# Reordering three units of a fused scan kernel, with the norms' roots as a power on GpSimd

## The chip, the cores and the metric

The kernel runs on one Trainium2 chip, on all 8 of its cores; each core computes one of the 8 batch elements and exchanges nothing with the others. The metric is device time in microseconds (us) of the slowest core. The engines of a core are TensorE (PE), VectorE (DVE), ScalarE (ACT), GpSimd (POOL) and SyncE (SP, which here only issues DMAs).

## The reference

Per batch element, in fp32: a token mixer over 1024 image tokens of width 64, joined with 512 text tokens to 1536 tokens; a layer norm and a two-way selective scan with a residual; another layer norm, and a feed-forward network on the 767 tokens with the largest router weight.

```
h = where(y >= 0, y, a * y),  y = ((gamma * (q k^T)) v) Wo + bo      # 1024 image tokens
h = concat(h, txt)                                                   # 1536 tokens
x = layernorm(h)
for each direction:                       # forward and flipped
    n = x * rsqrt(mean(x*x) + eps) * w
    xc = silu(conv4(n Wx)),  z = n Wz
    dt, B, C = split(xc Wp);  delta = softplus(dt Wd + b)
    s[t] = exp(delta A) * s[t-1] + delta B xc    # 128 channels x 16 states
    out += ((sum_n C s) + D xc) * silu(z) @ Wout
h = h + x + out
x = layernorm(h);  w = x wr + br;  sel = top 767 of w
h = h + x;  h[sel] += w[sel] * (gelu(x[sel] W1 + b1) W2 + b2)
```

## The kernel before

The 1536 tokens are three chunks of 512 (0 and 1 are image, 2 is text). Direction and chunk make six units, `UNITS = [(1,2),(0,0),(0,1),(1,1),(0,2),(1,0)]` as (direction, chunk), with unit numbers `u` 0 to 5. A unit has 8 pairs `j` of state tiles; `J = 8u + j` numbers all 48 pairs. Each state tile is 128 partitions (8 channels by 16 states) by 512 steps. For each pair:

- PE spreads delta and delta*x from 32 rows to 128 partitions (`spread_delta`, `spread_du`, two fp32 matmuls each; the two kinds use different row groups of the array and run at once when they are issued interleaved).
- ACT turns the spread delta into decays in PSUM (`decays`, L604, two instructions).
- DVE multiplies the spread delta*x by B (`products`, L1334) and scans (`scans`, L1377, two instructions). For pairs 4 and 7 of units 0 to 4, and pair 4 of unit 5, the product is POOL's (`drive_product`, L415), fed by a DMA.
- POOL multiplies the states by C (`c_product`, L400), and PE adds the result into the unit's output bank (`sums`, two `add_state`; an even pair uses two column groups and an odd pair the other two, so an even and an odd one overlap).

Around the pairs a unit has `conv_z`, `conv_x`, `raw_delta`, `b_rows`, `c_rows` and `skip` on PE; `session` (a load of the silu table, silu, a load back), `raw`, `softplus` and the copies on ACT; `finish_delta` and `delta_x` on POOL; `gate` (L1386) on DVE and `project` on PE when its sums are complete. `keep_clock` and `keep_side` are matmuls on zeros that only keep PE busy.

All order is written out by hand: each engine has one program, and semaphores tie them together. An engine that waits holds up everything behind it in its own program. DVE's program for pair J is `products(J+1)`, `scans(J)`; PE's is the spreads of J+2 and J+3, then sums of J-2 and J-1 at even J; ACT's is `decays(J+2)` and the unit's other pieces, and around the last two units some of those pieces stand ahead of the decays.

Every layer norm needs 1/sqrt of a variance. ACT computes Ln and then Exp with scale -0.5 (`root`, L533 and L535; `root3`, L630 and L632), and DVE refines the result with four small instructions (`newton`, L1256 to L1259). The first norm of the text chunk is `norm` on DVE; those of the image chunks are ACT's `mean_and_squares`, `variance` and `middle`, and DVE's `image_norm`. The last norm is `norm3(m, ...)` for the chunks in the order 1, 2, 0 (m = 0, 1, 2): for m = 0 and 1 ACT sums while it copies the residual out (`copy_out`, `mean_and_squares3`, `middle3`), after units 3 and 4; for m = 2 DVE does all, after unit 5. Then DVE compares every router weight with all others (`compare`, L1468 and L1473), PE counts the ranks, and the feed-forward (`hidden`, `ffn_out`, `turn_out`) runs beside that on PE and ACT.

Of the kernel before, what the change touches and what calls it, by code (L numbers as in the profile page):

```python
# [19 lines left out]
P = 128  # L20
# [22 lines left out]
HID_BANKS = [(0, 1), (2, 4), (0, 1)]  # L43
# [27 lines left out]
def build(nc, T, out):  # L71
    with ExitStack() as ctx:
# [48 lines left out]
        slope_neg = sb("slope_neg", [P, 1])  # L121

# [4 lines left out]
        stat = sb("stat", [P, NC, 15, TC])  # L127
        S1, MEAN, VAR, VE, LOG, R0, NW, RSTD, SLOPE, MIDDLE = 0, 1, 2, 3, 5, 7, 9, 11, 13, 14
# [32 lines left out]
        stat3 = sb("stat3", [P, 12, NT])  # L161
        WT, Q, DOT = 4, 6, 8
# [14 lines left out]
        a_exp = sem("a_exponential")  # L177
# [10 lines left out]
        ln_log, ln_exp = sem("norm_log"), sem("norm_exp")  # L188
# [17 lines left out]
        n3_log, n3_exp = sem("norm3_log"), sem("norm3_exp")  # L206
# [93 lines left out]
        LN_STEPS, N3_STEPS, SUMS = 14, 15, 5  # L300
        IMAGE_LN_STEPS = 6
# [17 lines left out]
        LAST_OUT = bank[5]  # L319
# [37 lines left out]
        def _(pool):  # L357
            g_ = nc.gpsimd
            g_.memset(x_pair[:, :], 0.0)
# [17 lines left out]

            def c_product(u, j):
# [38 lines left out]

            pool.wait_ge(ssm_in, 16)
# [8 lines left out]
            for u in range(NU):  # L427
                for j in range(PAIRS):
                    if pair(u, j) < NU * PAIRS - 1:
# [5 lines left out]
                    if j == (4 if u == 1 else 3) and 0 < u < NU - 1:  # L435
                        finish_delta(u + 1)
# [8 lines left out]
            for m, c in enumerate(FINAL_ORDER):  # L445
                pool.wait_ge(n3, n3_at(m, N3_STEPS))
                g_.tensor_tensor(x_sum[:, tiles(c), :], resid[:, tiles(c), :], xl[:, tiles(c), :], ALU.add).then_inc(x_summed, 1)
# [5 lines left out]
        def _(act):  # L453
# [6 lines left out]
            nc.scalar.preload_act_table_set("natural_log_exp_and_others")  # L460
# [64 lines left out]

            def root(c):

                n = chunk_ready(c) - 1
                if n == 0:
                    act.wait_ge(ln, ln_at(0, 7))  # L530
                else:
                    act.wait_ge(ve_done, c + 1)
# [1126 lines left out]
```

## Time and profile before

| what | value |
|---|---|
| runs | 250.60, 250.72, 251.02 us, median 250.72 |
| the profiled execution, its own time | 250.25 us |
| its span on the slowest core (core 5) | 248.5 us |
| the other cores' spans | 245.0 to 248.3 us |
| busy on core 5: PE, DVE, ACT, POOL | 227.6, 213.2, 146.0, 154.9 us |

The span runs from the first to the last instruction of a core; the 1.75 us between it and the execution's time lie outside the profile. The profile's page shows core 5. Matmuls are pipelined and their ends modelled, so a busy PE need not be PE at its peak. In the rows below, the number behind "idle before" is how long the engine stood still, and behind the arrow is what ended that; "issue" is a wait that the profile can't name. A matmul in fp32 leaves two records.

### The profile page before, as it was taken

The page shows a single profiled execution, that of the slowest core. Times are in us where ns is not written, and L with a number is a line of the kernel's source. Part 1 is how long each engine was busy: PE and PEld are TensorE (multiplying, and loading weights), DVE is VectorE, ACT ScalarE, POOL GpSimd, SP SyncE. Part 2 cuts the span into 40 slices and gives each one's busy share as a digit, 9 for nine tenths or more (in the row PEclk, how much of TensorE's full clock was granted, in tenths as well). Part 3 has the DMA queues.
Part 4 walks back from the last instruction along what each step waited for, and adds up shares of the span by engine and source line. Part 5 has one row for each costly group of instructions (what it writes and reads, how often), then busy time and mean ns, then how long its engine had stood idle before and what let it go on. Part 6 is the DMA issues. An engine that isn't in the chain of part 4 may idle for free.

```text
span 248.5 us, 3324 instructions; the slowest of 8 cores (245.0 to 248.5 us)
## 1 busy us (share of the span) xinstructions
PE 227.6 (92%) x979; PEld 86.7 (35%) x979; DVE 213.2 (86%) x290; ACT 146.0 (59%) x301; POOL 154.9 (62%) x85
## 2 busy tenths in 40 slices
PE   6998898898999998999999999999979998978880
PEld 2632342224332334233433334433422262224450
DVE  2759889989592996999999999999997669999993
ACT  2395245895776665589456974398652249223650
POOL 3110352565913999989998999989983872580101
PEclk9999999999799999999999999999995579999995
DMA  6569643000444002443044403442141000000002
GB/s 141 187 193 313 191 65 50 12 0 10 48 56 48 9 3 25 49 57 43 4 48 57 48 16 35 48 57 32 20 48 16 3 0 0 1 1 3 0 0 63
DMA packets 7448, 12.43 MB, mean 50 GB/s; under 512 B 1956, under 2 KB 2212, under 8 KB 7432
## 3 DMA queue, kind: packets, MB, share of 16 engines
q1 hardware_dynamic: 6992, 11.24, 27.2%
q10 hardware_dynamic: 440, 1.00, 1.3%
q8 instruction: 8, 0.13, 0.2%
q14 instruction: 8, 0.07, 0.1%
HBM read 6.07 MB, written 0.39 MB: 26 GB/s over the span
## 4 chain that ended last, share of the span: by engine, by line
PE 71%; DVE 15%; issue 6%; ACT 4%; DMA 2%; DVEq 0%
PE psum L787 70%; DVE states L1377 3%; DVE states L1473 3%; DVE states L1334 3%; DMA front<-in_first 2%; ACT psum L604 2%; DVE states L1468 2%; PE psum L833 1%; ACT x_sq L482 1%; DVE x_sq L1437 1%; DVE x_rms L1563 0%; ACT resid L482 0%; DVE du L1353 0%; DVE x_rms L1315 0%; DVE stat L1436 0%
## 5 line engine op out<-in xcount | busy, mean ns | idle before, releaser
L604 ACT ACTIVATE psum<-psum,a_neg 128x512 f32<-128x512 f32 x96 | 59.8, 657 | 40.8 <-PE psum L787 40.5
L787 PE MATMUL psum<-delta,pick 32*128 32x512 f32 x192 | 68.6, 660 | 0.0
L400 POOL TENSOR_TENSOR front<-gamma,c_all 128x1024 f32<-128x1024 f32 x24 | 56.3, 2361 | 13.6 <-PE psum L787 9.4
L400 POOL TENSOR_TENSOR front<-states,c_all 128x1024 f32<-128x1024 f32 x19 | 44.5, 2355 | 21.1 <-DVE x_mid L1442 6.6
L787 PE MATMUL psum<-du,pick 32*128 32x512 f32 x148 | 50.4, 658 | 3.6 <-DVE states L1334 2.3
L1334 DVE TENSOR_TENSOR states<-psum,b_all 128x1024 f32<-128x1024 f32 x37 | 44.7, 1209 | 8.9 <-issue 7.9
L1377 DVE TENSOR_TENSOR_SCAN states<-psum,states 128x512 f32<-128x512 f32 x38 | 46.0, 1248 | 0.7 <-ACT psum L604 0.5
L787 PEld LDWEIGHTS psum<-delta,pick 32*128 32x128 f32 x192 | 21.7, 189 | 33.7 <-issue 31.1
L1377 DVE TENSOR_TENSOR_SCAN gamma<-psum,gamma,states 128x512 f32<-128x512 f32 x24 | 29.2, 1264 | 0.6 <-ACT psum L604 0.5
L787 PE MATMUL psum<-front,ssm_weights 128*32 128x512 f32 x176 | 27.1, 624 | 0.7 <-POOL front L409 0.7
L415 POOL TENSOR_TENSOR u_drive<-u_drive,b_all 128x1024 f32<-128x1024 f32 x11 | 25.9, 2354 | 0.0
L400 POOL TENSOR_TENSOR gamma<-states,c_all 128x1024 f32<-128x1024 f32 x4 | 9.4, 2359 | 26.2 <-DVE states L1377 18.8
L787 PEld LDWEIGHTS psum<-du,pick 32*128 32x128 f32 x148 | 17.8, 192 | 13.1 <-issue 10.3
L787 PE MATMUL psum<-zeros 128*128 128x512 f32 x34 | 19.7, 661 | 0.0
L787 PE MATMUL psum<-front 64*128 64x512 f32 (+2 forms) x56 | 14.5, 528 | 3.6 <-DVE states L1334 2.8
L787 PE MATMUL psum<-xc,bc_w 128*128 128x512 f32 x24 | 14.1, 671 | 0.4 <-ACT delta L578 0.4
L1377 DVE TENSOR_TENSOR_SCAN gamma<-psum,states 128x512 f32<-128x512 f32 x12 | 13.8, 1200 | 0.0
L1243 DVE TENSOR_TENSOR front<-gamma,psum 128x1024 f32<-128x1024 f32 x8 | 9.7, 1218 | 3.5 <-DMA gamma<-in_gamma_t 2.4
L787 PE MATMUL psum<-x_pair,tap_w 128*128 128x512 f32 x24 | 11.9, 618 | 0.2 <-ACT x_pair L542 0.2
L1473 DVE TENSOR_SCALAR_CACHE_REDUCE states<-x_pair,stat 128x1024 bf16<-128x1024 f32 (+7 forms) x14 | 11.5, 835 | 0.0
L787 PEld LDWEIGHTS psum<-front,ssm_weights 128*32 128x32 f32 x176 | 4.2, 109 | 19.1 <-issue 9.6
L1386 DVE TENSOR_TENSOR y_gate<-psum,sz 128x512 f32<-128x512 f32 x6 | 4.1, 691 | 7.4 <-PE psum L787 7.4
(158 smaller groups left out, 312.6 us busy)
## 6 DMA issues: line engine op xcount, KB each, us to landing
u_drive<-du SPq DMA_DIRECT2D x22, 256.0 KB
gamma<-in_gamma_t SPq DMA_DIRECT2D x8, 512.0 KB, 10.0
ssm_weights<-in_pack_ssm ACTq DMA_DIRECT2D x1, 708.0 KB, 9.2
front<-in_first SPq DMA_DIRECT2D x1, 504.0 KB, 5.6
ffn_weights<-in_pack_ffn SPq DMA_DIRECT2D x1, 360.0 KB, 12.0
out<-x_rms SPq DMA_DIRECT2D x1, 256.0 KB, 2.7
mix_weights<-in_pack_mix ACTq DMA_DIRECT2D x1, 128.5 KB, 8.3
resid<-in_txt ACTq DMA_DIRECT2D x1, 128.0 KB, 6.3
```

The lines of the kernel that those rows point to most:

```text
L400: g_.tensor_tensor(y_part(J), states_of(d, 2 * j, 2), c_all[:, u % 2, :].rearrange("p (o t) -> p o t", o=1).to_broadcast([P, 2, CH]), ALU. ...
L415: g_.tensor_tensor(o, o, b_all[:, u % 2, :].rearrange("p (o t) -> p o t", o=1).to_broadcast([P, 2, CH]), ALU.mult).then_inc(u_driven[slot], 1)
L482: last = a.activation(target[t], x[t], func, **{k: f[t] if k in ("bias", "accum_out") else f for k, f in kw.items()})
L604: a.activation(o[:, :], o[:, :], ACT.Exp, scale=a_neg[:, n:n + 1]).then_inc(decay_done, 1)
L787: return t_.matmul(o, lhsT, rhs, start=start, stop=stop, **kw)
L833: last = t_.transpose(bank[TURN_BANK[c]][:, q * P:(q + 1) * P], x_rms[:, c, q, :, :].rearrange("p a d -> p (a d)"), ident)
L1243: v.tensor_tensor(mixed[:, at, :], gamma[:, hh, s:s + 2, :], psum[:, b:b + 2, :], ALU.mult).then_inc(sc_mixed, 1)
L1334: v.tensor_tensor(drive[:, own(J) % 3, :, :], psum[:, DU_BANK:DU_BANK + 2, :], b_all[:, u % 2, :].rearrange("p (o t) -> p o t", o=1).to_br ...
L1377: v.tensor_tensor_scan(o[:, way], bank[DL_BANK + 2 * (J % 2) + i][:, way], driven, 0.0 if before is None else o[:, end:end + 1], ALU.mult, ...
L1386: v.tensor_tensor(y_gate[:, :], Y_BANK[:, :], sz[:, d, cols(c)], ALU.mult).then_inc(gated, 1)
L1468: last = v.scalar_tensor_tensor(hi[:, j * P:(j + 1) * P], w_row[:, j * P:(j + 1) * P], w, W["before"], ALU.is_le, ALU.mult, accum_out=row_ ...
L1473: last = v.tensor_scalar(hi[:, at], w_row[:, at], w, 0.0, ALU.is_le, ALU.add, accum_out=row_sum[:, slot, j:j + 1])
```

## The change

- The roots: `root`, `root3` and `newton` go. POOL raises variance + eps to the power -0.5 with one `tensor_tensor` (`roots`, `roots3`, 128x8 or 128x4 elements). ACT no longer needs its logarithm table for the first norm, starts with the silu table, and the exponential of `a_log` moves from the start to just ahead of the first decays, with the sign change that DVE did.
- `variance(0)` on ACT goes ahead of `decays(3)`; for m = 0 and 1 the variance of `norm3` is ACT's too, and `norm3` is one piece on DVE instead of two. POOL waits for the whole of `norm3(0)` and `norm3(1)` before the C products of pairs 39 and 44.
- Unit 1: on PE `skip(0)` goes behind `spread_du(9)`, the sums are spread over pairs 8 and 9, `raw_delta(2)` follows them, one `keep_clock` goes, `skip(1)` and DVE's `gate(0)` move from j = 1 to j = 3; `image_norm(1)` goes behind `products(10)`; on ACT the decays come first in every pair, so `session(2)` comes behind `decays(11)`.
- Units 4 and 5: on ACT `decays` comes first too, so `copy_out(3)` and `mean_and_squares3(0)` come behind `decays(39)` and `middle3(0)` behind `decays(40)`; on PE the sums of pairs 38 and 39 come around `spread_delta(42)`, ahead of `spread_du(43)`; `weight_rows(0)` moves from j = 1 to j = 2; a `keep_clock` and a `keep_side` go.
- The feed-forward of the chunks m = 0 and 1 starts sooner: `hidden(0)` on PE in pair 46, `hidden(1)` right behind `project(5)`, and the table of gelu is loaded right after the last decays. It uses other PSUM banks.

```
 ACT:
             for u in range(1, NU):
                 for j in range(PAIRS):
+                    if pair(u, j) + 2 < NU * PAIRS:
+                        decays(pair(u, j) + 2)
                     if (u, j) == (1, 1):
                         session(2)
-                    if (u, j) == (NU - 1, 5):
-                        root3(1)
                     if (u, j) == (NU - 2, 5):
                         copy_out(u - 1)
                         mean_and_squares3(0)
                     if (u, j) == (NU - 2, 6):
                         middle3(0)
-                    if pair(u, j) + 2 < NU * PAIRS:
-                        decays(pair(u, j) + 2)
-                    if (u, j) == (NU - 2, 7):
-                        root3(0)
...
+            nc.scalar.preload_act_table_set("gelu_apprx_tanh_and_others")
+            weight_row(1)
+            act.wait_ge(part_done, pair(NU - 2, PAIRS - 1) + 1)
+            hidden(0)
+            turned(1)
+            hidden(1)
             copy_out(NU - 1)
-            root3(2)
-            nc.scalar.preload_act_table_set("gelu_apprx_tanh_and_others")
-            hidden(0)
+            ffn_out(0)
             weight_row(2)
...
 POOL:
+            def roots(n):
+                c = NORM_ORDER[n]
+                if n == 0:
+                    pool.wait_ge(ln, ln_at(0, 7))
+                else:
+                    pool.wait_ge(ve_done, n)
+                g_.tensor_tensor(stat[:, c, RSTD:RSTD + 2, :], stat[:, c, VE:VE + 2, :], minus_half[:, :, :], ALU.pow).then_inc(rooted, 1)
...
                 if u == NU - 2 and j == 7:
-                    pool.wait_ge(n3, n3_at(0, 8))
-                if u == NU - 1 and j == 0:
                     pool.wait_ge(n3, n3_at(0, N3_STEPS))
                 if u == NU - 1 and j == 4:
-                    pool.wait_ge(n3, n3_at(1, 8))
-                if u == NU - 1 and j == 5:
                     pool.wait_ge(n3, n3_at(1, N3_STEPS))
...
+                    if (u, j) == (0, 2):
+                        roots(1)
+                    if (u, j) == (0, 6):
+                        roots(2)
+                    if (u, j) == (NU - 2, 7):
+                        roots3(0)
+                    if (u, j) == (NU - 1, 4):
+                        roots3(1)
                     if pair(u, j) < NU * PAIRS - 1:
                         c_product(u, j)
...
 PE:
                         turn(1)
                         sums(2)
+                        sums(3)
                         for i in range(2):
                             spread_du(J + 3, i)
+                        sums(4)
                         conv_x(2, SIDE)
-                        for k in range(3, 6):
-                            sums(k)
...
+                    elif J == PAIRS + 1:
+                        for i in range(2):
+                            spread_delta(J + 2, i)
+                        sums(5)
+                        sums(6)
+                        sums(7)
+                        raw_delta(2)
+                    elif (u, j) == (NU - 1, 0):
+                        sums(J - 2)
+                        for i in range(2):
+                            spread_delta(J + 2, i)
+                        sums(J - 1)
+                        for i in range(2):
+                            spread_du(J + 3, i)
...
 DVE:
+                if (u, j) == (1, 1):
+                    image_norm(1)
                 scans(J)
-                if (u, j) == (1, 0):
-                    image_norm(1)
-                if j == 1:
+                if j == (3 if u == 1 else 1):
                     gate(u - 1)
                 if u == NU - 2 and j == 7:
-                    norm3(0, BEFORE_ROOT)
-                if u == NU - 1 and j == 0:
-                    norm3(0, AFTER_ROOT)
+                    norm3(0)
                 if u == NU - 1 and j == 4:
-                    norm3(1, BEFORE_ROOT)
-                if u == NU - 1 and j == 5:
-                    norm3(1, AFTER_ROOT)
+                    norm3(1)
```

## Rows read from the trace of the kernel before

**Rows 1.** Span and mean granted clock of two cores

```profile
core 5: 248.5 us, clock 0.948
...
core 7: 245.0 us, clock 0.961
```

**Rows 2.** Core 5 by stages: start and end, length, then busy of PE, PEld, DVE, ACT, POOL

```profile
140.00:160.00 20.00, 20.00 (x93) 7.68 (x91) 20.00 (x18) 12.09 (x21) 20.00 (x11) 1.00 0.30 34
...
230.00:240.00 10.00, 9.29 (x61) 4.97 (x62) 10.00 (x34) 6.21 (x13) 0.73 (x1) 1.00 0.00 0
```

**Rows 3.** Core 2 in order of time, text norm: start, length, engine, line

```profile
9.16 0.17 DVE L1284 TENSOR_SCALAR stat<-stat 128x4 f32<-128x4 f32 x1
...
12.20 0.61 PE L833 MATMUL psum<-mix_weights,x_rms 128*128 128x128 f32 x4
```

**Rows 4.** POOL on core 5, groups of one shape: busy, mean ns

```profile
L400 POOL TENSOR_TENSOR front<-gamma,c_all 128x1024 f32<-128x1024 f32 x24 | 56.3, 2361 | 13.6 <-PE psum L787 9.4 <-DVE gamma L1377 3.1 <-DVE stat L1438 1.1
...
L447 POOL TENSOR_TENSOR x_rms<-resid,x_mid 128x256 f32<-128x256 f32 x3 | 2.2, 743 | 6.7 <-DVE x_mid L1442 6.7
```

**Rows 5.** Core 2 in order of time, first image norm

```profile
43.39 0.20 ACT L508 ACTIVATE stat<-stat 128x4 f32<-128x4 f32 x1
...
45.35 0.16 DVE L1256 TENSOR_TENSOR stat<-stat 128x8 f32<-128x8 f32 x1
...
46.16 0.69 DVE L1315 TENSOR_TENSOR x_rms<-x_mid,stat 128x512 f32<-128x512 f32 x1
```

**Rows 6.** Core 2 in order of time, unit 1

```profile
74.17 1.28 ACT L560 ACT_TABLE_LOAD   x1
74.34 1.98 PE L787 MATMUL psum<-x_pair,tap_w 128*128 128x512 f32 x4
...
79.09 0.69 DVE L1386 TENSOR_TENSOR y_gate<-psum,sz 128x512 f32<-128x512 f32 x1 [4.25 <-PE psum L787]
...
80.01 1.13 PE L787 MATMUL psum<-delta,pick 32*128 32x512 f32 x4
...
81.16 1.24 ACT L604 ACTIVATE psum<-psum,a_neg 128x512 f32<-128x512 f32 x2 [2.30 <-PE psum L787]
...
83.08 0.69 ACT L574 ACTIVATE soft<-psum,ssm_weights 128x512 f32<-128x512 f32 x1 [0.68 <-PE psum L787]
...
84.45 1.07 PE L787 MATMUL psum<-front,ssm_weights 128*32 128x512 f32 x8
...
95.34 0.69 PE L787 MATMUL psum<-delta,pick 32*128 32x512 f32 x1
...
96.69 1.23 DVE L1334 TENSOR_TENSOR states<-psum,b_all 128x1024 f32<-128x1024 f32 x1 [2.35 <-issue]
```

**Rows 7.** Core 2 in order of time, PE standing still ahead of unit 1

```profile
60.81 1.20 PE L787 MATMUL psum<-du,pick 32*128 32x512 f32 x4 [1.23 <-DVE du L1353]
```

**Rows 8.** Core 5, one stretch; third column from the end is the granted clock

```profile
62.00:64.00 2.00, 2.00 (x5) 0.95 (x4) 2.00 (x3) 1.92 (x11) 1.82 (x1) 0.60 0.45 46
```

**Rows 9.** Core 2 in order of time, units 4 and 5

```profile
178.97 1.21 ACT L604 ACTIVATE psum<-psum,a_neg 128x512 f32<-128x512 f32 x2
180.11 1.06 ACT L482 ACTIVATE x_mid<-resid,stat 128x64 f32<-128x64 f32 x4
...
184.72 1.10 PE L787 MATMUL psum<-du,pick 32*128 32x512 f32 x1 [1.32 <-DVE states L1334]
...
188.04 0.16 DVE L1256 TENSOR_TENSOR stat<-stat 128x4 f32<-128x4 f32 x1 [1.10 <-ACT stat L632]
...
204.22 1.23 DVE L1334 TENSOR_TENSOR states<-psum,b_all 128x1024 f32<-128x1024 f32 x1 [2.51 <-issue]
```

**Rows 10.** Core 2, granted clock (third column from the end) in a later stretch

```profile
193.00:195.00 2.00, 2.00 (x11) 0.24 (x9) 0.22 (x1) 0.00 (x0) 1.70 (x1) 0.50 0.00 0
```

**Rows 11.** Core 2 in order of time, DVE in the last norm

```profile
227.31 0.17 DVE L1436 TENSOR_SCALAR stat<-stat 128x4 f32<-128x4 f32 x1
...
228.43 0.16 DVE L1256 TENSOR_TENSOR stat<-stat 128x4 f32<-128x4 f32 x1
```

More of the change, by code:

```diff
@@ L416, in drive_product @@
                                  ALU.mult).then_inc(u_driven[slot], 1)
+            pool.wait_ge(pool_fills, 1)
+            roots(0)
             pool.wait_ge(ssm_in, 16)
@@ L434, in _ @@
                         g_.memset(xl_t[:, :], 1.0).then_inc(ones_row, 1)
-                    if j == (4 if u == 1 else 3) and 0 < u < NU - 1:
+                    if j == 3 and 0 < u < NU - 1:
                         finish_delta(u + 1)
@@ L524, in new_resid @@
                 last.then_inc(resid_done, 1)
[L526 to L532, printed above, removed]
-                a.activation(stat[:, c, LOG:LOG + 2, :], stat[:, c, VE:VE + 2, :], ACT.Ln).then_inc(ln_log, 1)
-                act.wait_ge(ln_log, n + 1)
-                a.activation(stat[:, c, R0:R0 + 2, :], stat[:, c, LOG:LOG + 2, :], ACT.Exp, scale=-0.5).then_inc(ln_exp, 1)
             def normed(c):
@@ L655, in mean_and_squares3 @@
                        bias=each(stat3[:, MEAN, tiles(c)]), accum_out=each(stat3[:, VAR, tiles(c)]))
+                act.wait_ge(var3_done, m + 1)
+                a.activation(stat3[:, VE, tiles(c)], stat3[:, VAR, tiles(c)], ACT.Copy, scale=1.0 / DM, bias=EPS).then_inc(ve3_done, 1)
             def middle3(m):
@@ L681, in _ @@
             mean_and_squares(0)
+            variance(0)
             decays(3)
-            variance(0)
-            root(0)
             middle(0)
@@ L888, in stood @@
                 else:
-                    pe.wait_ge(drive_done, own(NU * PAIRS))
+                    pe.wait_ge(scanned, 2 * NU * PAIRS)
                     o = LAST_OUT
@@ L1045, in _, with hidden @@
             END = NU * PAIRS
+            def hidden(m):
+                pe.wait_ge(ffn_in, 16)
+                pe.wait_ge(ones_row, 1)
+                pe.wait_ge(xt_copied, 2 * m + 2)
+                if m == 0:
+                    pe.wait_ge(drive_done, own(END))
+                if m == 1:
+                    pe.wait_ge(scanned, 2 * (END - 1))
+                if m == 2:
+                    pe.wait_ge(y_t_done, 1)
+                    pe.wait_ge(added, NU)
+                for hg in range(2):
+                    mm(bank[HID_BANKS[m][hg]][:, :], W["w_1"][:, hg * P:(hg + 1) * P], xl_t[:, cols(FINAL_ORDER[m])])\
+                        .then_inc(hid_mm, 1)
             def spreads(J, K):
@@ L1093, in _ @@
             c_rows(1)
-            skip(0)
             for i in range(2):
                 spread_du(9, i)
+            skip(0)
             sums(0)
@@ L1159, in _ @@
                         weight_rows(1)
+                        hidden(0)
                     if j == 7:
@@ L1210, in _ @@
             turn3(2)
-            ffn_out(0)
             ffn_out(1)
@@ L1418, in _, with norm3 @@
             mix(2)
-            dve.wait_ge(pool_fills, 1)
-            def norm3(m, steps):
+            dve.wait_ge(pool_fills, 2)
+            def norm3(m):
                 c = FINAL_ORDER[m]
@@ L1444, in norm3 @@
                 assert len(todo) == N3_STEPS
-                for i in steps:
+                for i in range(N3_STEPS):
                     if i < SUMS and not own_sums:
@@ L1450, in norm3 @@
                         dve.wait_ge(out_mm, last_unit(c) + 1)
-                    if i == SUMS and not own_sums:
-                        dve.wait_ge(var3_done, m + 1)
                     if i == 6:
@@ L1536, in _ @@
             compare(1)
-            norm3(2, BEFORE_ROOT)
-            norm3(2, AFTER_ROOT)
+            norm3(2)
             for k in range(2, len(PIECES)):
```

149 lines of the change are left out of this document (60 added, 89 removed).

## The prediction

> **What bounds the kernel now.** I read the views in this order: spans and clock by core, the busy time by stages, then core 2 in order of time at each place that the diff touches. (Core 2 and not the slowest, core 5, because core 5 runs at a granted clock of 0.60 in a stretch at 62 to 64 us [rows 8], which would blur what unit 1's order costs.) The spans differ by 3.5 us between cores 5 and 7, and the mean clock with them [rows 1]: the clock is one of the things that set the time. By stages, a unit in the middle keeps DVE, PE and POOL all busy for 20.00 of 20.00 us, and the end of the kernel keeps DVE busy for 10.00 of 10.00 [rows 2]. So the middle units can't move; time can come or go only where DVE stands still, and at the end, where each DVE instruction taken away is time. DVE stands still at four places of the diff: ahead of the gate of unit 0 (4.25 us) and ahead of the first product of unit 2 (2.35 us), both in unit 1 [rows 6]; ahead of the second half of the last norm's first chunk (1.10 us) and ahead of pair 45's product (2.51 us), at the junction of units 4 and 5 [rows 9]. There PE stood still for 1.32 us waiting for DVE, at 183.4 to 184.72 [rows 9], and later its granted clock is 0.50, the 1.2 GHz level, instead of 1.00, the 2.4 GHz one [rows 10].
>
> **The power on GpSimd.** No row shows it. It has 8 elements per partition (4 in the last norm); a POOL tensor_tensor takes 2.36 us at 1024 elements and 0.74 us at 256 [rows 4]. The line through these two gives 0.2 us at 8 elements, the cheap end; the dear end is the 1024-element one, 2.36 us, for a power may cost more per element than a product. I take 0.74, the nearest row in size. What covers it: in the text norm the variance is done at 9.33 and PE first transposes x_rms at 12.20 [rows 3]; with 0.69 us for x_rms [rows 5] and two handovers, a power of up to about 1.9 us is free there. In the last norm of m = 2 the variance is done at 227.48 and the refinement began at 228.43 [rows 11], with two DVE instructions on the weights between; free up to about 0.85 us. At 0.74 both hide; at 2.36 the text norm pays about 0.4 and the last norm about 1.5 us.
>
> A rule of the Trainium skill (GPSIMD Engine Reference, section 2.1, Instruction dispatch) speaks against the power: the first call of freshly loaded code there pays about 6 us in addition. No POOL row here shows such a charge, and none is a power. By it the text norm would be about 4 us late and the kernel near 254 us.
>
> **Prologue.** In the first image norm the four refinement steps go from DVE, 45.35 to 46.16, 0.8 us [rows 5]; x_rms, the transposes behind it and the next scan come sooner by that. Against it, ACT's two variance instructions, of 0.20 us each [rows 5], now go ahead of the decays of pair 3, for which DVE waits; I charge 0.36. Net -0.44 us. The roots' going from ACT and the missing table load are beside other work (PE and DVE), nothing.
>
> **Unit 1, on PE and ACT.** Here I follow the queue as it will be, with the old rows' durations. The sums of pairs 3 and 4 now lie ahead of `conv_x(2)`; pair 3 runs beside pair 2, pair 4 costs 1.0 us. So `conv_x(2)` begins at 75.3 instead of 74.34 and ends at 77.3 [rows 6]. The `keep_clock` is gone, so `spread_delta(11)` follows at 77.3 instead of 80.01. ACT must now do `decays(11)` ahead of `session(2)`: 1.15 us after the spread's start, as before (80.01 to 81.16), 1.24 long, then a table load of 1.28, a silu of 0.69, a second of about 0.6, and a load back of 1.28 [rows 6]. That puts the silu's end at 81.6 (before: table load at 74.17, silu right behind `conv_x`, about 77.0), `raw_delta(2)` soon after, and raw and the relu behind it, 0.69 each, at 83.5 to 84.8. `b_rows(2)`, which stood behind PE's sums at 84.45 + 1.0 = 85.45, now waits for ACT until 84.8: 0.65 sooner. But behind it PE now has `skip(1)` (half of `conv_x`, 0.99) and the sums of pairs 8 and 9 (1.0 for both), which stood ahead of it. The spreads of pair 13 that hold the first drive of unit 2 go from 95.34 to 95.34 - 0.65 + 1.99 = 96.7, +1.3 us, and DVE, which waited for them with 2.35 us at 96.69 [rows 6], waits longer. The 4.25 us of waiting ahead of the gate go, but into this wait. If ACT starts the decays when the first of the two spreads stands, half a spread (0.55) sooner, it is +0.75; if in addition the end of `b_rows` is not held by the load back, about +0.4. So +0.4 to +1.3; I take +0.8. Moved with it and costing nothing: `image_norm(1)`, the gate (DVE has 6.6 us of waiting in this unit), `finish_delta(2)` one C product sooner on POOL. What is queued behind ACT's new wait is `raw`, `softplus` and `decays(12)`, all counted above.
>
> **Units 4 and 5.** Decays first gives DVE the scans of pair 39 about 0.8 us sooner, at about 181.3 done. But the copies, squares, both decays and `middle3(0)` are now one line on ACT: from `decays(39)` (which began at 178.97 behind 2.5 us of copies and squares [rows 9]) done at about 180 if it waits for nothing else, or 178.8 at best as PE's spreads allow; then 2.5 of copies and squares, 0.2 of variance, 1.2 of `decays(40)` and 1.06 of `middle3(0)` [rows 9]: ending at 183.75 from 178.8. DVE, at `norm3(0)` in one piece, waits 2.5 us for that, does 1.8 us of norm, and reaches the product of pair 41 at 185.6 and of pair 42 at 189.05, where it was at 189.6 (188.04 [rows 9] and eight small instructions). It is 0.6 ahead there, with the 1.10 us wait gone. PE, however, gets the spread that waited from 183.4 to 184.72 only at about 186.75, standing still for 4 us, not 1.32; the clock falls again, I think. At half clock the sums of 38 and 39, whose 1.94 us now lie ahead of `spread_du(43)`, eat the 0.6: pair 45's product at 204.3 against 204.22 [rows 9]. I charge +0.1. `norm3(1)` loses 0.9 us of refinement and handover and gains about as much waiting for `middle3(1)`: 0.
>
> **The end.** The refinement of m = 2 goes, four instructions from 228.43 on, 0.8 us [rows 11, 5], on an engine that is busy for 10.00 of 10.00 us [rows 2]: -0.8. The sooner feed-forward is PE's and ACT's, 9.29 and 6.21 of those 10 us, beside DVE's comparisons: 0. It would cost if the last weight row, now behind `ffn_out(0)` on ACT, came late for DVE; DVE has comparisons that don't need it.
>
> **The sum.** -0.44 + 0.8 + 0.1 - 0.8 = -0.34 us. Against the profiled execution's own 250.25 (span 248.5 and 1.75 around it) that is 249.9; the median of the runs is 0.47 above it, so 250.4 on the median's scale.
>
> **Rivals.**
> (a) The clock. The fall at the junction is worth much: core 7, with a higher mean clock, is 3.5 us shorter than core 5 [rows 1]. If with the new order all cores keep the clock or get it back as soon as core 7, the slowest core gains 2 to 3.5 us: 250.4 - 2.7 = 247.7. For it: weights and sums come closer together. Against it: a standstill of 4 us is longer than the one that brought the fall.
> (b) The other side: the half clock lasts one stretch longer at the junction, as core 5 against core 7, since behind the standstill PE has less to do (a `keep_clock` and a `keep_side` are gone) and stands in front of `norm3(0)` longer. It decides if the clock is still at 0.50 when pair 45 is spread; +2 us or a little more: 252.5. In unit 1 the same can befall one core: PE now stops for about 1.3 us ahead of `raw_delta(2)`, as long as the 1.23 us stop at 59.6 to 60.81 [rows 7] behind which core 5's clock fell and core 2's did not [rows 8]; that is some 0.8 us, and lies in the range.
> (c) The power is dear, 2.36 us or more: the end loses its 0.8 and pays 1.5, the prologue 0.4: 250.4 + 0.4 + 1.5 + 0.8 = 253.1, 252.5 to 253.5. If only the first power is slow, the text norm alone pays, a microsecond for each beyond 1.9: at 0.74 + 3 it would be 252.2. A quarter of this rival's chance is for that; it is the mechanism of the rule told above.
> (d) Unit 1's order does pay: what I have as +0.8 is a gain of about the 0.9 us that the sooner `spread_du(9)` gives, or more, up to the 2.35 us of waiting at unit 2's first product: 250.4 - 0.8 - 1.2 = 248.4.
> (e) The change does nothing: gains and losses cancel to within the measurement, 250.7.
>
> **How the numbers follow.** Forecast with (e) as its upper part, 0.45, own range 249.5 to 251.3; (a) 0.18; (b) 0.17; (c) 0.08; (d) 0.12. Differences under 0.2%, 0.5 us, can't be told from none here. The forecast's share splits into 0.19 faster, 0.17 same, 0.09 slower, since its middle is 0.3 below the median. With (a) and (d) that is 0.49 faster; with (b) and (c) 0.34 slower. The range from 247.6 to 252.8 leaves out half of (a), a third of (b) and half of (c).
>
> **What would show it.** Right: POOL's power rows well under 0.85 us and x_rms transposed at 12.2; DVE's wait ahead of unit 0's gate gone and that ahead of unit 2's first product grown to over 3 us; in unit 1 ACT's table load behind the decays of pair 11; DVE waiting some 2.5 us for `middle3(0)` between two instructions of `norm3(0)`; a half clock from about 185; in the last norm 0.8 us less from the variance to the weight. Wrong: the first product of unit 2 no later than before, or a granted clock near 1.00 between 186 and 200, or a power of over 1 us.

## The result and the profile after

| | median, us | ratio to the kernel before [95% interval] |
|---|---|---|
| before | 250.72 | |
| changed | 254.65 (254.07 to 255.14) | 1.0156 [1.0121, 1.0191] |

The change made the kernel 3.9 us slower. The forecast of 250.4 us and its range up to 252.8 were both too low. The spans by core say at once that there is not one time to explain but several. Span and mean granted clock of the first five cores, changed kernel:

```profile
core 0: 252.3 us, clock 0.933
core 1: 251.0 us, clock 0.938
core 2: 248.1 us, clock 0.953
core 3: 250.4 us, clock 0.938
core 4: 242.2 us, clock 0.970
```

Before, the cores lay within 3.5 us [rows 1]; now they lie 10 us apart, nearly in the order of their clocks. Core 4 is faster than any core of the kernel before, core 2 stands where core 2 stood (248.3), and core 0 sets the time. Where core 0 loses its clock is seen in its stretches from 60 us on (third column from the end is the granted clock):

```profile
60.00:62.00 2.00, 2.00 (x9) 0.73 (x8) 1.97 (x4) 0.25 (x2) 0.11 (x1) 0.89 0.24 27
62.00:64.00 2.00, 2.00 (x5) 0.50 (x4) 1.97 (x2) 1.97 (x11) 2.00 (x1) 0.50 0.46 48
...
66.00:68.00 2.00, 2.00 (x6) 0.50 (x4) 1.82 (x2) 0.29 (x2) 2.00 (x2) 0.50 0.48 50
...
70.00:72.00 2.00, 2.00 (x9) 0.50 (x10) 0.00 (x0) 0.06 (x1) 1.66 (x1) 0.55 0.46 64
72.00:74.00 2.00, 2.00 (x8) 0.40 (x9) 1.88 (x4) 2.00 (x5) 0.00 (x0) 1.00 0.48 56
```

From about 61.5 to 72 us the core runs at the lower level, 1.2 GHz. What went ahead of the fall, and what a spread costs behind it, in order of time on PE of core 0:

```profile
59.80 1.20 PE L791 MATMUL psum<-du,pick 32*128 32x512 f32 x4 [1.23 <-DVE du L1359]
...
63.97 2.08 PE L791 MATMUL psum<-du,pick 32*128 32x512 f32 x4
65.98 2.08 PE L791 MATMUL psum<-xc,diag_w 128*128 128x512 f32 x2
```

The stop of 1.23 us is the old one [rows 7]. The spreads and the skip behind it take 2.08 us each; in core 2 of the same execution, whose clock stayed, the same two take 1.22 and 1.13. I read the length at half clock from the granted clock of successive half microseconds, for every core:

| | cores that fell at 61 to 63 us, and for how long | cores at half clock from the junction (about 185 us) on, and for how long |
|---|---|---|
| before | one of 8: 3.4 us | all 8: 17.1 in five, 10.2 to 13.7 in three |
| changed | four of 8: 10.2, 6.8, 6.8, 6.8 us | all 8: 17.1 in six, 20.5 in one, 3.4 in one (core 4) |

That is one execution of each. The mean clocks of the others agree: each of the changed kernel's five has at least one core at 0.933, as core 0 here, and in the 96 executions of the kernel before that took under 254 us no core is below 0.947.

To compare cores I count from the text norm's transposes (12.20 on core 2 before [rows 3]), since the cores start their work up to 2 us apart. Each number is the start of a row less the start of that row; the last is the span less it.

| | gate of unit 0 | gate of unit 1 | gate of unit 4 | end |
|---|---|---|---|---|
| before, core 2 | 66.89 | 95.18 | 182.97 | 236.10 |
| changed, core 2 (no fall at 61 us) | 68.37 | 95.37 | 182.87 | 235.82 |
| changed, core 0 (10.2 us at half clock) | 72.82 | 99.83 | 187.32 | 240.29 |
| changed, core 4 (no fall at 61 us, 3.4 us at the junction) | 68.21 | 95.21 | 180.66 | 230.85 |

Core 0 is 4.45 us behind core 2 at unit 0's gate and 4.47 us at the end: what is lost there is not made up, as the middle units have no room [rows 2]. The cores with 6.8 us are 2.1 to 2.4 us behind at the end. In core 2, which before and after runs at half clock for 17.1 us from the junction on, the change gains 0.28 us.

The power itself, on POOL of core 0 (minimum, median, maximum in ns):

```profile
L387 POOL TENSOR_TENSOR stat<-stat,minus_half x3: 1637/1642/1653, 8.1 to 65.4; 128x8 f32<-128x8 f32 x3
L395 POOL TENSOR_TENSOR stat<-stat,minus_half x3: 1007/1016/1019, 186.9 to 232.0; 128x4 f32<-128x4 f32 x3
```

and the text norm with it, core 2 in order of time, which answers to [rows 3]:

```profile
9.36 0.17 DVE L1297 TENSOR_SCALAR stat<-stat 128x4 f32<-128x4 f32 x1
...
9.68 1.65 POOL L387 TENSOR_TENSOR stat<-stat,minus_half 128x8 f32<-128x8 f32 x1 [6.87 <-DVE stat L1297]
...
11.44 0.69 DVE L1298 TENSOR_TENSOR x_rms<-x_mid,stat 128x512 f32<-128x512 f32 x1 [1.91 <-POOL stat L387]
...
12.28 0.63 PE L837 MATMUL psum<-mix_weights,x_rms 128*128 128x128 f32 x4
```

A power of 8 elements takes 1.64 us and one of 4 elements 1.02. DVE waits 1.91 us for it, and PE transposes at 12.28 instead of 12.20. The long power just hides.

Unit 1 in core 2, where the clock stayed, answers to [rows 6]; ACT, PE and DVE in order of time:

```profile
78.89 1.28 ACT L577 ACT_TABLE_LOAD   x1
...
80.92 1.13 PE L791 MATMUL psum<-xc,delta_w 128*128 128x512 f32 x2 [1.48 <-ACT xc L564]
...
84.02 1.12 PE L791 MATMUL psum<-xc,bc_w 128*128 128x512 f32 x2 [0.90 <-ACT delta L595]
...
95.61 0.69 PE L791 MATMUL psum<-delta,pick 32*128 32x512 f32 x1
...
96.96 1.22 DVE L1340 TENSOR_TENSOR states<-psum,b_all 128x1024 f32<-128x1024 f32 x1 [2.56 <-issue]
```

The table load has gone from 74.17 to 78.89, behind the decays; PE now stops 1.48 us and 0.90 us for ACT, and no core's clock fell behind either stop; the first product of unit 2 is 0.27 us later. And the junction, core 2, which answers to [rows 9]:

```profile
182.83 1.05 ACT L510 ACTIVATE x_mid<-resid,stat 128x64 f32<-128x64 f32 x4
...
183.99 0.43 DVE L1441 TENSOR_TENSOR x_sq<-x_mid,ffn_weights 128x256 f32<-128x256 f32 x1 [2.46 <-ACT x_mid L510]
...
187.07 1.19 PE L791 MATMUL psum<-du,pick 32*128 32x512 f32 x1 [3.40 <-DVE states L1340]
...
205.44 1.22 DVE L1340 TENSOR_TENSOR states<-psum,b_all 128x1024 f32<-128x1024 f32 x1 [2.29 <-issue]
```

`middle3(0)` comes late, DVE waits 2.46 us for it, and PE stands still 3.40 us where it stood 1.32.

### The profile page after: what moved, and what is told of

The parts are those of the page before. It is cut to its first block, busy times and chain, and to the rows that moved or that the text cites. A ratio compares the mean times of both kernels' runs of the same rounds, so it can differ in the third digit from the quotient of the medians.

```text
span 252.3 us, 3284 instructions; the slowest of 8 cores (242.2 to 252.3 us)
## 1 busy us (share of the span) xinstructions
PE 228.3 (90%) x973; PEld 85.5 (34%) x973; DVE 209.3 (83%) x263; ACT 143.0 (57%) x291; POOL 163.0 (65%) x92
## 4 chain that ended last, share of the span: by engine, by line
PE 69%; DVE 13%; ACT 9%; issue 6%; DVEq 0%
PE psum L791 68%; DVE states L1474 3%; ACT psum L621 3%; DVE states L1340 2%; ACT x_sq L510 2%; DVE states L1469 2%; DVE states L1383 1%; ACT x_mid L510 1%; PE psum L837 1%; ACT soft L591 1%; DVE x_sq L1441 1%; DVE stat L1442 1%; ACT L577 1%; ACT delta L595 0%; DVE x_rms L1558 0%
## 5 line engine op out<-in xcount | busy, mean ns | idle before, releaser
L791 PE MATMUL psum<-du,pick 32*128 32x512 f32 x148 | 51.2, 685 | 5.2 <-DVE states L1340 3.8
L791 PE MATMUL psum<-front,ssm_weights 128*32 128x512 f32 x176 | 27.8, 625 | 0.0
L791 PEld LDWEIGHTS psum<-du,pick 32*128 32x128 f32 x148 | 17.2, 196 | 14.7 <-issue 12.0
L791 PE MATMUL psum<-zeros 128*128 128x512 f32 x28 | 15.3, 628 | 1.5 <-ACT x_pair L685 1.5
L387 POOL TENSOR_TENSOR stat<-stat,minus_half 128x8 f32<-128x8 f32 x3 | 4.9, 1644 | 9.4 <-DVE stat L1297 5.3
```

Source lines behind the costliest of these rows:

```text
L387: g_.tensor_tensor(stat[:, c, RSTD:RSTD + 2, :], stat[:, c, VE:VE + 2, :], minus_half[:, :, :], ALU.pow).then_inc(rooted, 1)
L791: return t_.matmul(o, lhsT, rhs, start=start, stop=stop, **kw)
```

## The experiments

Each is compared with the kernel before on its own chip; times there were 250.0 to 250.5. Results, in the order in which they ran:

| run | what it is | us | ratio [95% interval] |
|---|---|---|---|
| before_again | the kernel before | 250.63 | 0.9986 [0.9957, 1.0016] |
| keep8 | changed, stop ahead of unit 1 filled | 250.92 | 1.0004 [0.9978, 1.0030] |
| skip_first | changed, `skip(0)` ahead of `spread_du(9)` | 253.76 | 1.0122 [1.0083, 1.0161] |
| old_unit1 | changed, unit 1 as before | 251.51 | 1.0034 [1.0004, 1.0065] |
| keep8_keep41 | keep8, junction stop filled | 248.45 | 0.9925 [0.9896, 0.9955] |
| before_keeps | before, the same two stops filled | 248.55 | 0.9932 [0.9908, 0.9956] |
| roots_ff | roots and feed-forward alone | 246.46 | 0.9841 [0.9799, 0.9883] |
| keep8_old45 | keep8, units 4 and 5 as before | 247.51 | 0.9854 [0.9818, 0.9890] |
| keep8_act45 | keep8, ACT's part of that alone | 249.23 | 0.9970 [0.9950, 0.9990] |
| keep8_pe45 | keep8, PE's part of that alone | 250.09 | 1.0001 [0.9977, 1.0024] |
| roots_keep8 | roots_ff, stop ahead of unit 1 filled | 245.89 | 0.9833 [0.9795, 0.9872] |
| old45_keep41 | keep8_old45, first junction stop filled | 243.65 | 0.9733 [0.9699, 0.9766] |
| roots_keep41 | roots_keep8, first junction stop filled | 244.91 | 0.9741 [0.9694, 0.9788] |
| old45_keep42 | keep8_old45, both junction stops filled | 242.37 | 0.9668 [0.9633, 0.9703] |
| before_keep42 | before, all three stops filled | 245.55 | 0.9827 [0.9792, 0.9863] |
| roots_keep42 | roots_keep8, both junction stops filled | 242.86 | 0.9710 [0.9679, 0.9741] |

### What made the clock fall at 61 us

Two theories: the stop of 1.23 us ahead of the spreads of pair 8 decides, by chance in each core; or the new order of the matmuls behind it does. A third was that the roots, which shift GpSimd's C products, are behind it.

**before_again.** No edit.

> The kernel before, run as itself, for the granted clock of all cores in several executions. If the stop of 1.23 us ahead of unit 1 brings the clock down by chance alone, some cores of most executions show a lower mean clock (about 0.935 to 0.945) than the usual 0.954, as cores 0, 1, 3 and 5 of the changed kernel do, and the median would be no lower than theirs; if the changed kernel's order or roots bring it, no core of this kernel falls under about 0.945 and the time stays at 250.7 us.

One core of eight fell, at 62.8 us, for 3.4 us, as in the first profile of it; the time stayed at 250.63, and in its executions under 254 us no core's mean clock is below 0.948. By the expectation it is then the changed kernel's order or its roots that bring the long fall. The clock can fall behind the stop in the old order too, but shortly.

**keep8.**

```
             b_rows(1)
+            keep_clock(PAIRS)
             for i in range(2):
                 spread_du(8, i)
```

> The changed kernel with one matmul on zeros (about 1.0 us) put into PE's stop of 1.23 us ahead of the spreads of pair 8, nothing else. If that stop is what brings the clock down at 62 us, no core falls there: spans of 242 to 248.5 us, the time near 250 us, 4.5 us less than the changed kernel's 254.65. If the order of the matmuls behind the stop is the cause by itself, the fall stays and the time is 254 to 255 us.

No core fell at 61 us (one had fallen at 7.7 us, ahead of all that differs). Core 0 of it, the same place and the same stretch as above:

```profile
58.65 1.02 PE L791 MATMUL psum<-zeros 128*128 128x512 f32 x2
60.05 1.20 PE L791 MATMUL psum<-du,pick 32*128 32x512 f32 x4 [0.38 <-DVE du L1360]
```

```profile
62.00:64.00 2.00, 1.92 (x8) 0.81 (x6) 2.00 (x2) 1.97 (x11) 1.87 (x1) 1.00 0.46 48
```

One matmul on zeros, of about 1 us, takes 1.0156 to 1.0004, 3.8 us. With 0.37 us left of the stop no core falls there, so the stop is necessary for the fall. And the fall is the loss: keep8's cores reach unit 1's gate at 95.2 to 95.4 us (counted as above), just as the changed kernel's cores that did not fall, so up to there the zeros change nothing else.

**skip_first.**

```
+            skip(0)
             for i in range(2):
                 spread_du(9, i)
-            skip(0)
             sums(0)
```

> The changed kernel with skip(0) put back ahead of the spreads of pair 9 (the one PE order that differs between 61 and 72 us). If that order is why four cores run at half clock there for 7 to 10 us, the stretch is gone or as short as before (3.4 us in one core) and the time is about 250 to 251 us. If the order there doesn't matter, 254 to 255 us.

Four cores still fell: three for 3.4 us, one for 10.2, and that one (251.8 us, all others 248.2 to 249.6) set the time. So putting this one matmul back shortened the fall in most cores but not in the one that counts, and the expected 250 to 251 us did not come.

**old_unit1.** The order of unit 1 on PE, ACT, DVE and in GpSimd's program put back; the core of it:

```
                         turn(1)
                         sums(2)
-                        sums(3)
                         for i in range(2):
                             spread_du(J + 3, i)
-                        sums(4)
                         conv_x(2, SIDE)
-                    elif J == PAIRS + 1:
...
+                        for k in range(3, 6):
+                            sums(k)
```

> The changed kernel with all of unit 1's order as in the kernel before (PE, ACT, DVE, POOL); roots, units 4 and 5 and the feed-forward as changed. If unit 1's order costs the time through the clock, about 250 us and no long half clock at 62 to 72 us. If the roots on GpSimd cost it (1.64 us each at 128x8), 253 to 255 us.

Four cores fell at 61.5 to 62 us, each for 3.4 us and no longer; 251.51 us. So the fall comes as often without the new unit 1, but ends sooner. The mean clocks of all executions agree on the length: 8 of 40 cores of the changed kernel are at 0.933 or 0.934, 5 of 48 of skip_first and 2 of 96 of old_unit1. As before fell in one core of eight in both of its profiles and the kernels with the roots in three or four of eight, the frequency seems to go with the roots, the length with unit 1's order. The first half is a count of few cores in one profile each, and what in the roots would do it isn't settled.

### What the order of units 4 and 5 costs

**keep8_old45.** keep8 with these put back (the core of it; `norm3(1)`, GpSimd's waits for the norms and the `keep_clock` ahead of pair 42 go back with it):

```
 ACT, units 4 and 5:
-                        decays(pair(u, j) + 2)
                     if (u, j) == (NU - 2, 5):
                         copy_out(u - 1)
                         mean_and_squares3(0)
                     if (u, j) == (NU - 2, 6):
                         middle3(0)
+                        decays(pair(u, j) + 2)
...
 PE:
-                    elif (u, j) == (NU - 1, 0):
-                        sums(J - 2)
...
+                    elif (u, j) in ((NU - 2, 6), (NU - 1, 0), (NU - 1, 4)):
 DVE:
-                    norm3(0)
+                    norm3(0, range(8))
+                if u == NU - 1 and j == 0:
+                    norm3(0, range(8, N3_STEPS))
...
```

> keep8 with the order of units 4 and 5 put back as before (decays behind the copies on ACT, the last norm in two pieces, the sums of pairs 38 and 39 behind the spreads). If the standstill of 3.4 us that the new order makes at the junction costs more than the 1.3 us of the old one, this is faster than keep8's 250.9, by 1 to 2 us; if the two orders are worth the same, 250.5 to 251.3.

3.4 us faster than keep8 (0.9854 against 1.0004). With the roots on GpSimd and the old order, PE's stop at the junction is 1.02 us and the one behind it, ahead of the spread of pair 43, 0.82; before they were 1.32 and up to 1.88; with the new order the first is 3.40. In the profiled execution five of eight cores of keep8_old45 did not fall there at all; two fell for 6.8 us and one for 13.6; in keep8 six of eight had run at half clock for 17 to 24 us from there on.

**roots_ff.** Both old orders, no stop filled: old_unit1 with the edit above.

> The roots on GpSimd and the sooner feed-forward alone: units 1, 4 and 5 ordered as in the kernel before. If these two parts are worth what the quiet core's rows show (0.4 us in the prologue, 0.55 us at the end), 249.5 to 250 us against 250.5; if the long powers (1.64 us) cost, 251 us or more.

246.46 us, better than forecast by 3 us. The difference to old_unit1's 251.51 is again the order of units 4 and 5. PE in core 6 of it, the junction in order of time:

```profile
185.38 0.66 PE L795 MATMUL psum<-du,pick 32*128 32x512 f32 x1 [1.02 <-DVE states L1328]
...
189.65 1.22 PE L795 MATMUL psum<-du,pick 32*128 32x512 f32 x4 [0.82 <-DVE states L1328]
```

The half clock from the junction on lasts 3.4 to 6.8 us in six cores and 17.1 in one (none in one), against 10.2 to 17.1 before. So the roots and the feed-forward alone make the kernel 1.6% faster, and the two reorderings, as they stand, cost it 3%.

**keep8_act45 and keep8_pe45** divide the order of units 4 and 5. The first has only the ACT lines of the diff above, the second only the PE lines (and the `keep_clock` of pair 42 back).

> keep8 with ACT's order of units 4 and 5 alone put back (the copies, squares and middle3(0) ahead of the decays); norm3(0) stays one piece, PE's order stays changed. If the late middle3(0), which makes DVE wait 2.46 us and PE stand still 3.4 us, is what brings the long half clock, the stop falls to 1.0 to 1.5 us, and the time to about 247.5 us, that of keep8_old45. If PE's order behind the stop is the cause, it stays near keep8's 250.9.

> keep8 with PE's order of units 4 and 5 alone put back (the sums of pairs 38 and 39 behind both spreads, the keep_clock of pair 42). If ACT's order is the cause, the stop stays 3.4 us and the time 250 to 251 us; if PE's order is, about 247.5 us.

249.23 and 250.09 against keep8's 250.92 and keep8_old45's 247.51: ACT's order alone seems to give back a part (its interval just touches keep8's), PE's nothing that the intervals can tell. With ACT's old order the stop is still 2.44 us, since `norm3(0)` in one piece stands ahead of the product of pair 41, for which the spread of pair 42 waits, and DVE waits inside it for the power. DVE of core 3 of keep8_act45:

```profile
184.60 0.16 DVE L1444 TENSOR_TENSOR stat<-stat 128x4 f32<-128x4 f32 x1 [0.53 <-POOL stat L395]
```

With PE's old order the stop stays 3.40, as expected. So the wait for `middle3(0)` and the undivided norm together seem to make the stop; no run divides the norm alone.

The time of the slowest core hides something here. Behind the same stop of 3.40 us the half clock of keep8_pe45 lasts 6.8 us in five cores and 10.2 in three, where keep8's lasted 17 to 24 us in six. Five cores of keep8_pe45 have spans of 242.5 to 246.8 us; but four fall again at 207 to 209 us, for 10.2 us, and one of these sets the time. So what PE does behind a stop (here the old order, with one `keep_clock` more) bears on the length of the half clock, as in unit 1, and not the stop's length alone.

### Filling the stops

**keep8_keep41, before_keeps.** Both have keep8's line, and more matmuls on zeros ahead of the spreads of pair 41 (four for one, and three for one).

```
-                light = {..., 4: {1: 1, 4: 1, 7: 1}, 5: {}}
+                light = {..., 4: {1: 1, 4: 1, 7: 4}, 5: {}}
```

> The changed kernel with the stop ahead of unit 1 filled (one matmul on zeros, as in keep8) and the stop at the junction of units 4 and 5 filled too: four matmuls on zeros in place of one ahead of the spreads of pair 41. If the standstill of 3.4 us at the junction is what brings the half clock of 17 us there, it goes, and all cores have spans of about 242 us, as the two cores of keep8 whose half clock lasted only 3.4 us: about 244 us, 7 less than keep8's 250.9. If the clock there falls from something else, or the zeros only delay, 250 to 252 us.

> The kernel before with the same two stops filled (one matmul on zeros ahead of the spreads of pair 8; three in place of one ahead of those of pair 41). If the clock is the main thing in both kernels, it falls to about 245 us, and its difference to keep8_keep41 is what the change is worth at an even clock: by the sum of the prediction's other terms the changed kernel would be 0.5 to 2 us faster. If the zeros only delay, 250.5 us or more.

Both gained about 2 us (248.45 and 248.55), far less than the 7 and 5.5 us expected. In keep8_keep41 0.82 us is left of the stop, and three cores still fell behind it, for 13.6 us. In before_keeps seven cores still fell, at 189 to 191 us instead of 185, for 6.8 or 10.2 us: with the first stop filled, the next one (1.88 us, ahead of the spread of pair 43) is where they fall.

**roots_keep8, old45_keep41, roots_keep41, old45_keep42.** The same edits on the kernels with the old order of units 4 and 5: keep8's line, then `7: 2` (two for one ahead of pair 41), then `5: {0: 2}` (two for one ahead of pair 42).

> The roots on GpSimd and the sooner feed-forward with the old orders (roots_ff) and the stop ahead of unit 1 filled. If a half clock of 3.4 us at 61 to 66 us, which three cores of roots_ff show, costs the slowest core about a microsecond, 245 to 246 us against 246.5; if the junction alone sets the slowest core, 246 to 247.

> keep8_old45 with two matmuls on zeros in place of one at the junction, which fill the 1.02 us stop ahead of the spread of pair 42. If that stop is what still makes some cores fall at 185 to 190 us, all cores come to 239.5 to 241 us and the time to about 243; if the shorter stop behind it (0.82 us) does it, no gain: 247 us.

> The roots on GpSimd and the sooner feed-forward with all old orders and both stops filled (one matmul on zeros ahead of the spreads of pair 8, two in place of one ahead of those of pair 41). If unit 1's new order costs 0.4 to 1.3 us by itself as predicted, this is 242.4 to 243.3 us, faster than the 243.65 of old45_keep41, which differs from it in unit 1's order alone; if the new order gains, it is over 243.65.

> old45_keep41 with a second matmul on zeros ahead of the spreads of pair 42, against the stop of 0.82 us there. If that stop is why four cores still run at half clock for 6.8 us at 189 to 197 us, they come to about 240 us as the others and the time to 242 to 242.5 us; if not, 243.5 to 244.

245.89, 243.65, 244.91 and 242.37. roots_keep8 differs from roots_ff (246.46) by less than the interval tells. In old45_keep41 four cores still fell, at 188.7 to 190.7 us; with the second stop filled too, none did. roots_keep41 is over 243.65, the side on which unit 1's new order gains; but by the ratios (0.9741 and 0.9733) the two can't be told apart. PE of core 2 of old45_keep42, where 0.15 us is left of the first stop and nothing of the second:

```profile
184.75 0.66 PE L799 MATMUL psum<-du,pick 32*128 32x512 f32 x1 [0.15 <-DVE states L1341]
...
186.05 1.98 PE L799 MATMUL psum<-zeros 128*128 128x512 f32 x4
187.96 1.13 PE L799 MATMUL psum<-delta,pick 32*128 32x512 f32 x4
189.03 1.22 PE L799 MATMUL psum<-du,pick 32*128 32x512 f32 x4
```

All its cores have spans of 238.6 to 240.6 us. It is the fastest version found, 3.3% faster than the kernel before and 4.8% faster than the changed one.

**before_keep42, roots_keep42.** What is the zeros' and what the change's:

> The kernel before with zeros in all three stops: one matmul ahead of the spreads of pair 8, two in place of one ahead of those of pair 41, three in place of one ahead of those of pair 42 (where it stands still 1.88 us). If the clock was all, it comes to 243 to 244 us; the roots and the feed-forward are then worth the 1 to 1.5 us up to old45_keep42's 242.4. If the zeros do less for it, 246 to 248.

> The roots and the feed-forward with all old orders and the three stops filled as in old45_keep42; only unit 1's order differs from that. In cores whose clock did not fall, the new unit 1 brings the first product of unit 2 0.6 us sooner (counted from the text norm's transposes), so 243 us here against 242.4. If the longer C products of GpSimd beside the image norm don't matter, the same 242.4.

245.55 and 242.86. Filling the stops alone takes 1.7% off the kernel before; the roots and the feed-forward take another 1.2% (2.7 us), and unit 1's new order 0.5 us more. The intervals of the times don't separate that from nothing, but the cores do: all eight of old45_keep42 start unit 2's first product at 84.5 to 84.7 us (counted as above), those of roots_keep42 at 84.9 to 85.5, and those of before_keep42 at 84.2 to 84.7. In core 3, which kept its clock to the end of the scans in all three (counted as above):

| core 3 of | gate of unit 1 | gate of unit 4 | weights of the last norm's last chunk scaled | end |
|---|---|---|---|---|
| before_keep42 | 94.94 | 179.98 | 211.32 | 229.91 |
| roots_keep42 | 95.62 | 179.30 | 209.62 | 228.22 |
| old45_keep42 (new unit 1) | 95.27 | 179.07 | 208.87 | 227.55 |

The roots lose 0.68 us up to unit 1's gate and gain 2.4 us from there to the end of the last norm. Behind the last one nothing changes (18.59, 18.60 and 18.68 us to the end): the sooner feed-forward is worth nothing. Unit 1's new order is 0.35 us sooner at unit 1's gate.

## Why the prediction was wrong

**Where it was right, and where by luck.** In core 2, whose clock did not fall at 61 us, the sum came out: -0.28 us, -0.34 predicted. Partly that is luck. The junction, taken at +0.1, cost 0.95 us there, and two stretches that the sum put at nothing gained about as much. From pair 45's product to pair 47's, with `norm3(1)` between them, it was 0.41 us (pair 47's is at 214.63, 213.82 before); from there to the last norm's first step it was 0.51 us (225.58, 225.28 before).

- *The power* was sized between ends of 0.2 and 2.36 us and taken at 0.74; it is 1.64 and 1.02. The 1.9 us that were free in the text norm just covered it. That a power takes over 1 us was one of the prediction's signs of being wrong, and it came true without being the cause. Its first call (1.65 us) is as long as the others (1.64), and begins 0.15 us after the variance that it reads: the charge of 6 us for a first call of freshly loaded code, the rule of the Trainium skill (GPSIMD Engine Reference, section 2.1, Instruction dispatch) that was weighed there, does not show. That the 254 us worked out from it lie near the measured 254.65 is chance.
- *The prologue* gained as said: from the text norm's transposes to the spreads of pair 8, 47.94 us in core 2 against 48.61 before; -0.67, -0.44 predicted.
- *Unit 1's size* came out, its mechanism did not. `b_rows(2)` is at 84.02 (84.8 predicted), the spreads of pair 13 at 95.61 against 95.34, and DVE's wait behind them 2.56 us, not over 3. Less the prologue's gain and the 0.08 us of the start, unit 1 cost 0.9 us; 0.8 predicted. But the prediction charged that to the new order, and with the clock held the new order gains about 0.5 us (roots_keep42 against old45_keep42). What costs, by the rows, is the power, which pushes GpSimd's C products into the image norm; it is told in the last section.
- *The end* gained 0.55 us instead of 0.8. The power of 4 elements (1.02 us) is longer than the 0.85 us that are free, and DVE's first instruction beside it starts late. Core 2, from the variance to the weight, 1.37 us from start to start, where it was 1.12 to the refinement [rows 11] and 0.80 of refinement:

```profile
227.62 0.17 DVE L1440 TENSOR_SCALAR stat<-stat 128x4 f32<-128x4 f32 x1
228.07 0.43 DVE L1441 TENSOR_TENSOR x_sq<-x_mid,ffn_weights 128x256 f32<-128x256 f32 x1 [0.28 <-DVE stat L1440]
...
228.99 0.17 DVE L1443 TENSOR_TENSOR stat<-stat 128x4 f32<-128x4 f32 x1
```

- *The junction* went as walked as far as the stop: DVE waits 2.46 us (2.5 predicted), PE stands still 3.40 us (4 predicted).

**The step that failed** is the clock, in two terms.

The first is unit 1's: "that is some 0.8 us, and lies in the range". The event was named, but for one core and at another place: behind the new stop ahead of `raw_delta(2)`. That stop came (1.48 us), and no core fell there. The cores fell behind the old stop of 1.23 us ahead of pair 8's spreads, to which the sum gave no term; the change leaves that stop as it was and alters the order behind it. There it befell four cores of eight and lasted 6.8 to 10.2 us, where one core had fallen for 3.4 us before; it cost 2.1 to 4.5 us each, and the time is that of the slowest of eight. With one core in two hit, some core is hit in every execution: what is a chance for a core is nearly a certainty for the kernel. keep8 shows that this term alone is 3.8 of the 3.9 us.

The second is the junction's "+0.1", which adds little to the 3.9 us but hid a gain. Measured in core 2, pair 45's product is 0.95 us later than the start of unit 2 explains (205.44 against 204.22, less the 0.27 us of unit 2's first product). More, the sum set the new order against the old kernel, in which ACT's roots held DVE up for 1.10 us. It did not ask what the roots alone would do at the junction: they take that wait away, the two stops of PE fall to 1.02 and 0.82 us, and the half clock shortens from 10 to 17 us to mostly 3 to 7. The new order of units 4 and 5 gave that back: 3.4 us between keep8 and keep8_old45. The standstill of 4 us had been worked out; its price was wrong because the clock "falls again" was counted as no change.

**The rivals.** (b), the half clock lasting longer, is what happened, but in unit 1 and hardly at the junction where it was placed; it had 0.17. (a) happened in one core of eight (core 4, 242.2 us). (c) was half right in the power's duration and wrong in its price. (d) holds once the clock is held: unit 1's order gains about 0.5 us against the old order with the roots, and in the changed kernel that is lost in the clock.

**What stays open.** Why the kernels with the roots fell at 61 us in three or four cores of eight, where the kernel before fell in one, with the same stop of 1.23 us; and what exactly in unit 1's order prolongs the half clock (the place of `skip(0)` alone is not all of it).

## What to carry to other kernels

Ahead of a reordering, list every place where TensorE stands still near a point at which its clock fell in the trace, and price each stop that gets longer, or stays, with the longest half-clock stretch that any core shows behind it, not with the shortest; the slowest of eight cores finds it. Even that would have been too short for the stop ahead of unit 1, where 3.4 us became 10.2 with the order behind it: a reordering behind a stop needs a run. A matmul on zeros in a stop cost nothing here and tells how much of a loss is the clock, as long as no later stop takes the fall over, as in before_keeps. Cost the parts of a change separately against each other too: here one part paid by shortening a stop that another part lengthened again.

## What the runs showed of the hardware

- GpSimd's power takes 1.64 us for 8 elements per partition and 1.02 us for 4, where its product of 1024 elements takes 2.36 [rows 4].
- A tiny instruction of DVE can last as long as a product of GpSimd beside it. Core 2 of the changed kernel, the two instructions of the image norm in unit 1 and GpSimd's C products; the second has 128x4 elements and takes 0.17 us elsewhere:

```profile
69.23 1.11 DVE L1323 TENSOR_TENSOR x_rms<-x_mid,stat 128x512 f32<-128x512 f32 x1
70.26 2.32 DVE L1324 TENSOR_SCALAR stat<-stat 128x4 f32<-128x4 f32 x1
```

```profile
67.43 5.12 POOL L415 TENSOR_TENSOR front<-states,c_all 128x1024 f32<-128x1024 f32 x2
```

  It ends at 72.58, when the second of the products does (72.55); in core 3 of roots_keep42 and of old45_keep42 the two ends lie as close (72.10 and 72.08; 71.94 and 71.91). The power had pushed these two products behind it; before, the last of them ended at 69.88, as the image norm began. In core 3 of roots_keep42, beside the old order, the two instructions take 1.56 and 2.31 us, against 0.69 and 0.17 in before_keep42: this is where the roots lose their 0.68 us up to unit 1's gate. The Trainium skill (GPSIMD Engine Reference, section 1, Specifications) says that GpSimd's SBUF interfaces are shared with VectorE, with contention for VectorE's two-port modes and two-input instructions. `x_rms` has two inputs and takes 1.11 us here instead of 0.69 [rows 5], which agrees; the instruction that takes 2.15 us more than elsewhere has one input, and no row here tells in which mode it runs.
- With the same stop of 1.23 us ahead of it, one core's clock falls and another's does not, within one execution: four of eight fell in the changed kernel.
- Behind the same stop of 3.40 us the half clock lasted 17 to 24 us in six cores of keep8 and 6.8 or 10.2 us in all eight of keep8_pe45, whose PE has the old order there, with one `keep_clock` more.
